# An MLA layer with a routed low-rank feed-forward on eight cores: the first output-projection chunk inside the last head's steps, the identity loaded first, the last head's loads reordered

**Profiler page.** The page is one execution under the profiler, slowest core; times in us unless marked ns, Lnnn a source line. Parts: engine busy times, 40 slices in busy tenths (PEclk is TensorE's granted clock), DMA queues, the critical chain, the costliest instruction groups (busy, mean ns, idle before and its releaser), DMA issues.

```text
span 1564.8 us, 29181 instructions; the slowest of 8 cores (1556.9 to 1564.8 us)
## 1 busy us (share of the span) xinstructions
PE 1472.2 (94%) x10057; PEld 787.5 (50%) x10057; DVE 704.1 (45%) x1441; ACT 558.9 (36%) x963; POOL 161.3 (10%) x345
## 2 busy tenths in 40 slices
PE   1979999999899999999999999999985999999997
PEld 1434444444446555556665555665652444444443
DVE  4344621343455344444444445444412555555554
ACT  2233321111225555555555555555570111111111
POOL 2000010000212111212111212111220000000000
PEclk9979999999999999999999999999997999999999
DMA  9931362000393102121111222101278134333212
GB/s 207 228 132 39 117 118 46 13 1 1 61 168 63 26 20 49 35 48 35 35 23 37 46 37 45 38 16 31 49 128 228 32 118 135 120 103 115 95 55 81
DMA packets 93067, 116.39 MB, mean 74 GB/s; under 512 B 70656, under 2 KB 74880, under 8 KB 86656
## 3 DMA queue, kind: packets, MB, share of 16 engines
q1 hardware_dynamic: 80880, 75.58, 16.3%
q0 software_dynamic: 12048, 38.94, 15.5%
HBM read 115.70 MB, written 29.36 MB: 93 GB/s over the span
## 4 chain that ended last, share of the span: by engine, by line
PE 90%; DMA 5%; DVE 2%; ACT 1%; DVEq 1%; issue 1%; SPq 0%; ACTq 0%
PE PS L520 20%; PE PS L651 16%; PE PS L599 14%; PE PS L694 8%; PE PS L672 7%; PE PS L674 7%; PE PS L581 4%; PE PS L618 4%; PE PS L645 4%; PE PS L640 3%; DMA attn_spill<-AB 2%; DMA AF<-kvln 2%; PE PS L656 1%; PE PS L557 1%; PE PS L506 1%
## 5 line engine op out<-in xcount | busy, mean ns | idle before, releaser
L1069 ACT ACTIVATE AB<-PS,AF 128x512 bf16<-128x512 f32 (+3 forms) x640 | 396.7, 624 | 322.4 <-PE PS L674 304.3
L520 PE MATMUL PS<-AB 128*128 128x512 bf16 x1536 | 337.4, 382 | 6.3 <-ACT AB L991 6.3
L651 PE MATMUL PS<-AB 128*128 128x512 bf16 x1152 | 312.1, 379 | 0.6 <-DVE AB L912 0.6
L599 PE MATMUL PS<-AB 128*128 128x512 bf16 x1024 | 235.2, 382 | 19.2 <-DMA AB<-attn_spill 19.2
L520 PEld LDWEIGHTS PS<-AB 128*128 128x128 bf16 x1536 | 150.7, 98 | 188.9 <-issue 12.4
L694 PEld LDWEIGHTS PS<-AB 128*128 128x128 bf16 x2176 | 166.9, 98 | 129.0 <-issue 21.5
L694 PE MATMUL PS<-AB 128*128 128x129 bf16 x2176 | 229.3, 220 | 1.5 <-POOL AB L432 1.3
L672 PE MATMUL PS<-AB 128*128 128x512 bf16 (+3 forms) x640 | 221.9, 347 | 4.4 <-ACT AB L1069 3.3
L674 PE MATMUL PS<-AB 128*128 128x512 bf16 (+3 forms) x640 | 222.0, 347 | 0.0
L912 DVE TENSOR_TENSOR AB<-PS,AB 128x512 bf16<-128x512 f32 x96 | 66.4, 692 | 261.6 <-PE PS L651 261.6
L432 POOL TENSOR_TENSOR AB<-AB 128x128 bf16<-128x128 bf16 x256 | 113.7, 450 | 586.6 <-ACT AB L1069 585.7
(11 more groups left out here) (99 smaller groups left out, 1053.4 us busy)
## 6 DMA issues: line engine op xcount, KB each, us to landing
AB<-x SPq DMA_DIRECT2D x32, 1024.0 KB, 8.2
out<-AB SPq DMA_DIRECT2D x15, 1024.0 KB, 4.9
AB<-wab POOLq DMA_DIRECT2D x24, 512.0 KB, 13.9
AB<-ow POOLq DMA_DIRECT2D x16, 512.0 KB, 22.3
attn_spill<-AB SPq DMA_DIRECT2D x64, 128.0 KB, 2.3
AB<-qbn POOLq DMA_DIRECT2D x16, 384.0 KB, 8.6
AB<-kvb POOLq DMA_DIRECT2D x16, 256.0 KB, 7.0
kr_spill<-AB SPq DMA_DIRECT2D x32, 128.0 KB, 1.8
```

The lines of the kernel that those rows point to most:

```text
L520: m = e.matmul(PB(n % NBA), B(s + 128 * k, 128), B(HT(g, k), 512), start=(k == 0), stop=(k == 15), skip_group_check=True)
L599: m = e.matmul(PB(n % 3), B(P_AT[i % NA] + 128 * k, 128), B(ow_at(k) + 512 * g, 512), start=(k == 0), stop=(k == 15), skip_group_check=True)
L651: m = e.matmul(PB(bank), B(w + 128 * k, 128), QLAT(part, k), start=(k == 0), stop=(k == size - 1), skip_group_check=True)
L1069: e.activation(B(A_P + 512 * (st % NP) + o, w), PB(st % 2, o, w), ACT.Exp, bias=F(F_NB + h % 2, 1), scale=SCALE).then_inc(S["exp_act"], 1)
```

**Starting point.**

| what | value |
|---|---|
| time, median of 3 runs | 1571.56 us (1568.27 to 1767.35) |
| the profiled execution, its time | 1566.61 us |
| the profiled execution, span of the slowest core | 1564.8 us |
| spans of the 8 cores | 1556.9 to 1564.8 us |
| TensorE matmul busy | 1472.2 us (94%) |
| VectorE busy | 704.1 us (45%) |
| ScalarE busy | 558.9 us (36%) |
| GpSimd busy | 161.3 us (10%) |
| chain that ended last, by engine | PE 90%, DMA 5%, DVE 2%, ACT 1% |

**Reference program.**

```python
# x: (8, 2048, 2048) f32; per core x[c]
def attn(h):                       # h = layernorm(x)
    q = rmsnorm(h @ q_a_w) @ q_b_w            # 2048 -> 1536 -> 16 heads x 192
    kv_raw = h @ kv_a_w                       # 512 latent + 16 x 64 rope keys
    kv = rmsnorm(kv_raw[..., :512]) @ kv_b_w  # per head: 128 key + 128 value
    k = concat([kv[..., :128], kv_raw[..., 512:]])
    p = softmax(causal(q @ k.T / sqrt(192)))
    return (p @ v).reshape(T, 2048) @ o_w     # output projection
x = x + attn(layernorm(x))
# feed-forward on h2 = layernorm(x)
g = top2_softmax(h2 @ Wr.T)                   # 32 experts
out = einsum(g, h2 @ U, V)                    # rank 16 for each expert
x = x + out * (0.9 + 0.2 * (g @ sigmoid(attr @ Wa)))
```

**Modification.** The identity matrix is loaded ahead of x and has a semaphore of its own; TensorE's first transposes wait for it alone, and VectorE waits for the three small loads that are left in `const`. Three memsets go from VectorE to GpSimd, to an earlier place in its program. The four 512-column groups of the output projection of tokens 0 to 127 (64 matmuls) are spread over steps 2 to 37 of the last head, into banks 6 and 7, with VectorE's residual adds for them in the same steps. Their transposed operand comes in two loads: 15 heads (`at_pre`) when the last head begins, the 16th after its first 512 tokens are stored. On SyncE the loads of x for chunks 1 to 3 go behind the transposing loads 1 to 3; on GpSimd the loads of `ua`, `wrt`, `va` go to step 16 of the last head and wait for transposing load 1. Of the diff only the list of semaphore names is left out.

```diff
--- before.py
+++ after.py
@@ -211,6 +211,23 @@
 
 
 FILL = [fill_table(h) for h in range(NH)]
+O_FIRST, O_LAST = 2, 37
+
+
+def first_out_table():
+
+
+
+    table = [[] for _ in range(NS)]
+    todo = [(g, k) for g in (0, 1) for k in range(15)] + [(0, 15), (1, 15)]
+    todo += [(g, k) for g in (2, 3) for k in range(16)]
+    for n in range(O_FIRST, O_LAST + 1):
+        a, b = (len(todo) * (n + d - O_FIRST) // (O_LAST + 1 - O_FIRST) for d in (0, 1))
+        table[n] = todo[a:b]
+    return table
+
+
+O_FILL = first_out_table()
 NQ_STEP = [next(n for n in range(NS) for p in FILL[h][n] if p[1] == "nq" and p[5] == p[6])
            if h + 1 < NH else None for h in range(NH)]
 
...
@@ -303,9 +320,9 @@
 
 
         def sync_program(e):
+            e.dma_start(B(O_ID, 128), ident_h).then_inc(S["ident"], 16)
             for c in range(4):
                 sync_load_xa(e, c)
-            e.dma_start(B(O_ID, 128), ident_h).then_inc(S["const"], 16)
             e.dma_start(B(O_KEEP, 128), keep_h).then_inc(S["const"], 16)
             e.dma_start(F(F_QLN, 12), qln).then_inc(S["const"], 16)
             e.dma_start(F(F_KVLN, 4), kvln).then_inc(S["const"], 16)
...
@@ -334,13 +351,17 @@
                         sync_load_kr(e, h + 2)
                     sync_store_at(e, h, qg)
             e.wait_ge(S["pj_ev"], G_BASE[NH])
-            for c in range(4):
-                sync_load_xr(e, c)
+            e.wait_ge(S["s_pe"], NS * (NH - 1))
+            sync_turn(e, 0, 0, 15, "at_pre")
+            sync_load_xr(e, 0)
             sync_store_at(e, NH - 1, 0)
             e.wait_ge(S["at_st0"], 16 * 21)
-            e.wait_ge(S["s_pe"], NS * (NH - 1))
-            for c in range(NA):
-                sync_load_at(e, c)
+            sync_turn(e, 0, 15, 16, "at_in0")
+            sync_load_at(e, 1)
+            sync_load_at(e, 2)
+            sync_load_at(e, 3)
+            for c in range(1, 4):
+                sync_load_xr(e, c)
             for qg in range(1, 4):
                 sync_store_at(e, NH - 1, qg)
             e.wait_ge(S["at_ev"], 4 * NH)
...
@@ -390,9 +411,13 @@
 
         def sync_load_at(e, c):
 
-            dst = B(P_AT[c % NA], 2048).rearrange("p (f t) -> p f t", t=128)
-            e.dma_start_transpose(dst, attn_spill[128 * c:128 * (c + 1), :]).then_inc(
-                S[f"at_in{c % NA}"], 16)
+            sync_turn(e, c, 0, 16, f"at_in{c % NA}")
+
+        def sync_turn(e, c, k0, k1, done):
+
+            dst = B(P_AT[c % NA] + 128 * k0, 128 * (k1 - k0)).rearrange("p (f t) -> p f t", t=128)
+            e.dma_start_transpose(
+                dst, attn_spill[128 * c:128 * (c + 1), 128 * k0:128 * k1]).then_inc(S[done], 16)
 
         def sync_load_xr(e, c):
             e.dma_start(XR(c), x[128 * c:128 * (c + 1), :]).then_inc(S[f"xr_in{c % NX}"], 16)
...
@@ -410,6 +435,9 @@
                 pool_load_wab(e, w)
             e.wait_ge(S["pj_pe"], 1)
             pool_load_head(e, 1)
+            e.memset(strided_cols(AB, A_V + 128, 16, 132, 1), 1.0)
+            e.memset(strided_cols(AB, A_V + 2112 + 128, 16, 132, 1), 1.0)
+            e.memset(B(A_KR[1], 2048, 0, 64), 0.0).then_inc(S["set_rdy"], 1)
             e.wait_ge(S["qs_pe"], 4)
             for k in range(14):
                 pool_load_ow(e, k)
...
@@ -420,10 +448,6 @@
                 if h == NH - 2:
                     pool_load_ow(e, 14)
                     pool_load_ow(e, 15)
-                if h == NH - 1:
-                    e.dma_start(B(P_UA, 8192), ua).then_inc(S["wu"], 16)
-                    e.dma_start(B(P_WR, 512), wrt).then_inc(S["wrt"], 16)
-                    e.dma_start(B(P_VA, 8192), va).then_inc(S["wv"], 16)
                 for n, (qg, j, r) in enumerate(STEPS):
                     if j >= 4 * qg:
                         st = NS * h + n
...
@@ -431,6 +455,11 @@
                         dg = B(A_P + 512 * (st % NP) + 128 * r, 128)
                         e.tensor_tensor(dg, dg, B(O_KEEP, 128), ALU.mult).then_inc(
                             S["mask_rdy"], 1)
+                    if h == NH - 1 and n == 16:
+                        e.wait_ge(S["at_in1"], 16)
+                        e.dma_start(B(P_UA, 8192), ua).then_inc(S["wu"], 16)
+                        e.dma_start(B(P_WR, 512), wrt).then_inc(S["wrt"], 16)
+                        e.dma_start(B(P_VA, 8192), va).then_inc(S["wv"], 16)
 
         def pool_load_wab(e, w):
             s = w_slot(w)
...
@@ -452,7 +481,7 @@
             e.wait_ge(S["small"], 32)
             e.matmul(PB(7, 0, NE), B(O_WAB, 128, 0, NE), B(O_ATTRB, NE, 0, NE),
                      start=True, stop=True).then_inc(S["awb_pe"], 1)
-            e.wait_ge(S["const"], 64)
+            e.wait_ge(S["ident"], 16)
             e.wait_ge(S["aw_act"], 1)
             for c in range(4):
                 pe_tr(e, c)
...
@@ -489,11 +518,14 @@
                         pe_scores(e, st + 1)
                     for piece in FILL[h][n]:
                         pe_proj(e, *piece)
+                    if h == NH - 1:
+                        for g, k in O_FILL[n]:
+                            pe_first_out(e, g, k)
                     if st >= 1:
                         pe_pv(e, st - 1)
             pe_pv(e, NS * NH - 1)
 
-            for i in range(NTC + 2):
+            for i in range(1, NTC + 2):
                 pe_out_step(e, i)
 
         def pe_tr(e, c):
...
@@ -524,8 +556,6 @@
         def pe_out_step(e, i):
 
 
-            if i == 0:
-                e.wait_ge(S["wow"], 256)
             if i < NTC:
                 e.wait_ge(S[f"at_in{i % NA}"], 16 * (i // NA + 1))
                 pe_o(e, i, 0, 0, 16)
...
@@ -539,6 +569,8 @@
                                     B(P_Z + 512 * (c % 2) + 128 * k, 128), B(O_ID, 128))
                 m.then_inc(S["zt_pe"], 1)
             if i < NTC:
+                if i == 1:
+                    e.wait_ge(S["at_ev"], 4 * NH - 1)
                 pe_o(e, i, 1, 0, 8)
             if i >= 2:
                 if i == 2:
...
@@ -562,8 +594,6 @@
             if i >= 2:
                 pe_v(e, i - 2, 1)
             if i < NTC:
-                if i == 0:
-                    e.wait_ge(S["at_ev"], 4 * NH - 1)
                 pe_o(e, i, 2, 0, 16)
             if i >= 2:
                 pe_v(e, i - 2, 2)
...
@@ -589,6 +619,24 @@
                 pe_v(e, i - 2, 3)
             if i < NTC:
                 pe_o(e, i, 3, 8, 16)
+
+        def pe_first_out(e, g, k):
+
+            if g == 0 and k == 0:
+                e.wait_ge(S["wow"], 256)
+                e.wait_ge(S["at_pre"], 16)
+                e.wait_ge(S["pj_ev"], G_BASE[NH])
+            if g == 0 and k == 15:
+                e.wait_ge(S["at_in0"], 16)
+            if g >= 2 and k == 0:
+                e.wait_ge(S["x2_ev"], g - 1)
+            m = e.matmul(PB(o_bank(0, g)), B(P_AT[0] + 128 * k, 128), B(ow_at(k) + 512 * g, 512),
+                         start=(k == 0), stop=(k == 15), skip_group_check=True)
+            if k == 15:
+                m.then_inc(S["o_pe"], 1)
+
+        def o_bank(i, g):
+            return 6 + g % 2 if i == 0 else (4 * i + g) % 3
 
         def pe_o(e, i, g, first, end):
 
...
@@ -682,6 +730,8 @@
             e.wait_ge(S["exp_act"], st + 1)
             if n == 0:
                 e.wait_ge(S["pj_ev"], G_BASE[h + 1])
+            if st == 0:
+                e.wait_ge(S["set_rdy"], 1)
             if j == 0 and gen >= 2:
                 e.wait_ge(S["at_ev"], gen - 1)
             masked = j >= 4 * qg
...
@@ -770,7 +820,7 @@
             e.memset(B(O_OH, 32, 0, 64), 1.0)
             e.memset(B(O_OH + 32, 32, 64, 128), 1.0)
             dve_ln4(e, 0)
-            e.wait_ge(S["const"], 64)
+            e.wait_ge(S["const"], 48)
             for g in range(4):
                 c = 4 * g + 4
                 warm = g in (1, 2)
...
@@ -801,11 +851,6 @@
                 if m >= 1:
                     dve_q_sum(e, m - 1)
             dve_q_sum(e, 47)
-            e.wait_ge(S["pj_pe"], 1)
-            e.memset(B(A_KR[1], 2048, 0, 64), 0.0)
-            e.memset(strided_cols(AB, A_V + 128, 16, 132, 1), 1.0)
-            e.memset(strided_cols(AB, A_V + 2112 + 128, 16, 132, 1), 1.0)
-            e.drain()
             for num, (kind, whose, part, _, _) in enumerate(GROUPS[0]):
                 dve_proj(e, num, kind, whose, part)
             dve_bias(e, 0)
...
@@ -819,6 +864,10 @@
                         dve_bias(e, h + 1)
                     if st >= 1:
                         dve_gen(e, st - 1)
+                    if h == NH - 1:
+                        for g, k in O_FILL[n]:
+                            if k == 15:
+                                dve_add(e, 0, g)
             dve_gen(e, NS * NH - 1)
             for i in range(NTC + 2):
                 dve_out_step(e, i)
...
@@ -828,7 +877,7 @@
             if g == 0:
                 e.wait_ge(S[f"xr_in{i % NX}"], 16 * (i // NX + 1))
             e.wait_ge(S["o_pe"], 4 * i + g + 1)
```

(13 more changed lines are left out.)

**Predicted.** The prediction took TensorE, 94% busy, to bound the kernel. Its terms, 13 us at the start, 23.5 us at the last head and 1 us for the memsets, sum to 37.5 us, so 1534 us, range 1524 to 1549.

**After the run.** The kernel now needs 1.6% less time.

| | before | after |
|---|---|---|
| time, median | 1570.07 us (1568.27 to 1767.35, 4 runs) | 1542.24 us (1541.69 to 1548.58, 4 runs) |
| profiled execution, its time | 1566.61 us | 1542.58 us |
| its slowest core's span | 1564.8 us | 1540.5 us |

The ratio after to before is 0.9836, 95% interval 0.9801 to 0.987: 1.6% faster. In some executions of every kernel one die runs at a lower clock and the time is much longer (1767.35 us is one); they stand in the ranges and medians, and the ratios leave them out.

The account below looks back on a forecast made before the run.

Parts of the forecast that it names:

- 13 us: Start: with the identity loaded first, the first weight matmul comes at about 30 us, where it was 43.5; 13 us gained.
- 23.5: Tail: the last head ends at about 1185.5 us with chunk 0 done, against 1209.0; 23.5 us less.
- 7 of their 14.2 us: Last head, paced by ScalarE: the 64 matmuls take 14.2 us at 0.22 us each; 7 us disappear in its gaps.
- a wait of 5 us at step 2: Last head: TensorE waits for the first transposed load, issued near 1144 us and landing some 6 us later; costs 5 us.
- so I expect the 13 us to stay: After the start: weight block 7 had landed by 44.4 us, needed only at about 55, so the 13 us lead lasts.
- The memsets: Memsets moved from VectorE to GpSimd: may give 1 us.
- The rival, 1576 us: Last head: last column's load caught behind x; TensorE stands, both gains and clock lost; 1576 us; slower by over 2%: 0.02.

**Why the prediction came out as it did.**

The time, 1542.2 us, lies in the stated range of 1524 to 1549, but two terms of the sum were wrong: the gain was 27.8 us (24.3 us between the profiled spans), not 37.5. The prediction gave a chance of 0.74 to a gain of over 2%; the gain was 1.6%. Both large terms were too big (13 us measured as 4.0, 23.5 as 18.5), so no error made up for another; the wide range held the result.

**The main cause of the gain is the order of the last head's loads.** It was forecast as part of the 23.5 us. Before, TensorE stood 15.1 to 19.2 us after the last head and then began chunk 0 (tokens 0 to 127) at a granted clock of 0.50 (from 1192 to 1197 us): the store of the head's first 512 tokens, queued behind four loads of x, took 38 us to land, and the transposing load waited for it. With the first transposing load cut in two and, with the next three, ahead of x of chunks 1 to 3, and with `ua`, `wrt` and `va` issued later, that store took some 2 us, and the way from the last head's first mask to chunk 1 fell from 65.6 to 69.4 us to 47.7 to 50.9 us. With this order, none of the matmuls spread and the later loads issued at step 24 it is 48.5 us. Which part of the order does it, the place of x on SyncE or the later loads on GpSimd, no run shows.

**The spreading of the 64 matmuls was not needed for it.** The prediction let 7 of their 14.2 us disappear in the head's gaps, less a wait of 5 us at step 2. The wait was 5.0 to 7.1 us by core, and behind it the clock was granted at 0.50 for about 5 us, a cost the prediction had left out. On the profiled core these explain the shortfall, 23.5 us forecast and 18.5 measured: by an estimate 2.1 us for the longer wait and 2.5 us for 5 us at half the clock. Spread from step 12 and with GpSimd's loads at step 24, the distance is 44.3 us: so the spreading can hide about 4 us, and the change's early start lost them. Taken out of the change alone, with GpSimd's loads still at step 16, it left 53.7 to 56.4 us, as the head then reached its masks while GpSimd still waited for a load, and TensorE stood 5.2 to 7.8 us for them.

**The step that failed most: "so I expect the 13 us to stay".** The first weight matmul did come 12.6 us earlier, as worked out (30.9 us, forecast 30), but 4.0 us were left at the second group. The prediction checked that the weights would be there and did not check what else happens between. TensorE ran ahead of ScalarE, which copies the rope keys into four small buffers and stood 14.1 us for one of them: its store was issued 12 us earlier than before, but behind the same four loads of x, and landed at about 76 us where it had landed at 77.5. ScalarE's next work, for the fifth chunk, came late by it. The identity's move alone gave the kernel before 2.7 us (ratio 0.9983). With eight key buffers in the first group, and nothing else added to the change, the second group started at 92.05 us in place of 100.13, and the ratio went from 0.9836 to 0.9782, some 8 us.

**The memsets** (three, moved from VectorE to GpSimd) were put at 1 us. The first head's wait fell from 4.0 to 1.5 us at its longest, and the lead grew from 4.0 us to 5.8 between the second group and the last head: a little more than forecast; no run moved them alone.

**The rival, 1576 us,** in which the last column's load is caught behind x of chunk 0 and the weights, did not come: the store ahead of it landed in some 2 us. What it named, a wait of TensorE inside the last head that holds back the scores and lowers the clock, was there, for the first load and 7.1 us long.

**What to carry to other kernels.**

Where a wait at the start goes, ask of each engine what it does until the next point where all meet: a lead lasts only if the buffers and stores on the way are as early too. A small store in the same queue as megabytes of loads can become a wait for its buffer; here four more buffers gave 8 us, where the earlier start alone gave 2.7. Before work is spread into a stage, first try only the order of the loads, and begin the spread work where its operand has surely landed: in a queue run in order, a wait for it holds back all behind it, on GpSimd's queue as on TensorE's. And what is put last in a new order loses its slack: with x of chunk 1 behind the transposing loads, single cores waited up to 52.0 us for it in some executions.

**What the runs showed of the hardware.**

A 128 KB store took 22.7 us to land behind four 1 MB loads with the DMA engines full (median of five), and 1.9 us in the median over the kernel. A wait of TensorE of 7.1 us in the middle of its busiest stage brought the granted clock to 0.50 for about 5 us more. And the same load can land very late on one core of eight: the 2 MB of `ua` took 20.6 us on core 0 of the change; with the matmuls spread from step 12 they took 78.1 us on core 0 and 16.5 to 41.3 us on the others, while core 0 had a DMA share of 0.99 or more and moved only 26 to 58 GB/s between 1160 and 1200 us. No run here shows why.
